# A routed feed-forward layer of a two-layer decoder: three split products per tile against one plain fp32 product, experts summed in one bank

### Which function is being tuned?

```python
def _L0_ffn_ref(x, Wr, br, W1, W3, W2):        # x: layer norm, (2, 512, 128)
    logits = jnp.einsum('bsh,he->bse', x, Wr) + br
    routing_weights, expert_indices = jax.lax.top_k(logits, TOP_K)      # TOP_K = 2 of 8
    routing_weights = jax.nn.softmax(routing_weights, axis=-1)
    c = jnp.sum(jax.nn.one_hot(expert_indices, E, dtype=x.dtype) * routing_weights[..., None], axis=-2)
    gate = jnp.einsum('bsh,ehi->besi', x, W1)  # W1, W3: (8, 128, 256), W2: (8, 256, 128)
    up = jnp.einsum('bsh,ehi->besi', x, W3)
    h = jax.nn.silu(gate) * up
    y = jnp.einsum('besi,eih->besh', h, W2)
    return jnp.einsum('bse,besh->bsh', c, y)
...
x = x + _L0_ffn_ref(_layernorm(x), ...)
x = x + _L1_attn_ref(_layernorm(x), ...)
x = x + _L1_xattn_ref(_layernorm(x), ctx_1024, ctx_1024, ...)
x = x + _L1_ffn_ref(_layernorm(x), ...)        # buf[e, b, slot] <- token; relu; weighted sum back
```

### What was edited?

Gate, up and the slot gather take plain fp32 operands, and the high and low parts go. The routing weight of an expert is spread over 128 partitions by TensorE, and VectorE multiplies nT with it into the up product's input. The down product has W2 as weights and sums all experts of a sequence in one bank, which is kept, transposed back and added once. The norms are signalled tile by tile; wdisp is made when all of disp stands, and its transposes begin at the third step. The second feed-forward's weights are loaded right behind the first's. Banks and places of the self-attention's parts move.

```diff
-DPT_AT = [[(n // NY, n % NY) for n in range(B * NY) if n // 2 == it] for it in range(NY)]
+DPT_FROM = 2
...
-        disp = nc.alloc_sbuf_tensor_at("disp", [P, NT, E1, CAP], F32R, offset=offset_b)
+        disp = nc.alloc_sbuf_tensor_at("disp", [P, NT, E1, CAP], F32, offset=offset_b)
...
-        whi = nc.alloc_sbuf_tensor_at("whi", [P, E0, 2 * I0], F32R, offset=offset_e)
-        wlo = nc.alloc_sbuf_tensor_at("wlo", [P, E0, 2 * I0], F32R, offset=offset_e + 4 * E0 * 2 * I0)
...
-        xhi = nc.alloc_sbuf_tensor_at("xhi", [P, B, S], F32R, offset=offset_t)
-        xlo = nc.alloc_sbuf_tensor_at("xlo", [P, B, S], F32R, offset=offset_t + 4 * B * S)
+        boosted = totals[:, 0:2 * S].rearrange("p (i t) -> p i t", i=2)
+        yT0 = totals[:, 2 * S:3 * S]
...
-            sp.wait_ge(s.gu, C0 * len(UNITS))
+            sp.wait_ge(s.ffn0_in, 16)
...
-            pool.dma_start(whi[:, :, :], ffn0.rearrange("p (e m i) -> p e (m i)", e=E0, m=3)[:, :, 0:2 * I0]).then_inc(s.w_hi, 16)
             add_bias(0, 0)
             add_bias(0, 1)
-            pool.wait_ge(s.ffn0_in, 16)
-            pool.wait_ge(s.w_hi, 16)
-            for e in range(E0):
-                pool.tensor_tensor(wlo[:, e, :], ffn0_sb[:, e, 0:2, :].rearrange("p m i -> p (m i)"), whi[:, e, :], ALU.subtract).then_inc(s.w_lo, 1)
-            for b in range(B):
-                pool.wait_ge(s.x_hi, b + 1)
-                pool.wait_ge(s.nT, LN_AT[LN_F0, b] + 1)
-                pool.tensor_tensor(xlo[:, b, :], seq(nT, b), xhi[:, b, :], ALU.subtract).then_inc(s.x_lo, 1)
             attention(0)
             add_bias(1, 0)
             attention(1)
             add_bias(1, 1)
-            for b in range(B):
-                pool.wait_ge(s.n_hi, b + 1)
-                pool.tensor_tensor(xlo[:, b, :], N[:, b * TPB:(b + 1) * TPB, :].rearrange("p j d -> p (j d)"),
-                                   xhi[:, b, :], ALU.subtract).then_inc(s.n_lo, 1)
+            pool.wait_ge(s.disp, NT)
+            pool.wait_ge(s.pv, 2 * NPAIR)
             for j in range(NT):
-                pool.wait_ge(s.disp, j + 1)
-                if j == 0:
-                    pool.wait_ge(s.pv, 2 * NPAIR)
                 pool.tensor_tensor(
...
-                if k == LN_F0:
-                    act.copy(xhi[:, b, :], bank[7][:, :]).then_inc(s.x_hi, 1)
...
+            def keep_y0(b):
+                act.wait_ge(s.down, E0 * (b + 1))
+                for h in range(2):
+                    act.copy(yT0[:, h * 2 * P:(h + 1) * 2 * P], bank[4][:, h * 2 * P:(h + 1) * 2 * P]).then_inc(s.y0_kept, 1)
...
                     if i == NT + 1:
+                        if l == 0:
+                            act.wait_ge(s.diff, 1)
+                            act.activation(two[:, 1, 0:TPB], two[:, 0, 0:TPB], ACT.Exp).then_inc(s.ediff, 1)
...
-            act.wait_ge(s.diff, 1)
-            act.activation(two[:, 1, 0:TPB], two[:, 0, 0:TPB], ACT.Exp).then_inc(s.ediff, 1)
             for i in range(len(UNITS)):
                 for u in range(C0 * i, C0 * i + C0):
-                    act.wait_ge(s.gu, u + 1)
+                    act.wait_ge(s.gu, 2 * u + 1)
...
-                if i == E0 + 1:
-                    ln_out(LN_ATT, 0)
+                if i == E0:
+                    keep_y0(0)
             act.preload_act_table_set("natural_log_exp_and_others")
             ln_rstd(LN_X1, 0)
+            keep_y0(1)
...
-                    last = dve.tensor_scalar(N[:, b * TPB + j, :], src[:, b * TPB + j, :], moments[:, j, 0:1],
-                                             rstd[:, j:j + 1], ALU.subtract, ALU.mult)
-                last.then_inc(s.normed, 1)
+                    dve.tensor_scalar(N[:, b * TPB + j, :], src[:, b * TPB + j, :], moments[:, j, 0:1],
+                                      rstd[:, j:j + 1], ALU.subtract, ALU.mult).then_inc(s.normed, 1)
...
+                        else:
+                            softmax_two(0)
...
-            softmax_two(0)
-            dve.wait_ge(s.coef, 1)
+            def shared(i):
+                b = UNITS[i][0]
+                dve.wait_ge(s.spread, i + 1)
+                dve.wait_ge(s.nT, LN_AT[LN_F0, b] + 1)
+                dve.tensor_tensor(boosted[:, i % 2, :], seq(nT, b), bank[5][:, :], ALU.mult).then_inc(s.xs, 1)
+            def add_ffn0(b):
+                for h in range(2):
+                    dve.wait_ge(s.y0_back, 2 * b + h + 1)
+                    x2 = X[:, b * TPB + 2 * h:b * TPB + 2 * h + 2, :].rearrange("p j d -> p (j d)")
+                    dve.tensor_tensor(x2, x2, bank[(5 if b else 7) if h else 6][:, h * 2 * P:(h + 1) * 2 * P], ALU.add).then_inc(s.x_ffn, 1)
             residual(0, NPAIR - 1)
+            shared(0)
             dve.wait_ge(s.x_res, NPAIR)
             ln_moments(LN_F0, 1, X)
-            for i in range(len(UNITS) + 1):
-                if i < len(UNITS):
-                    for c in range(C0):
-                        u = C0 * i + c
-                        dve.wait_ge(s.act, u + 1)
-                        if i >= 2:
-                            dve.wait_ge(s.down, i - 1)
-                        dve.tensor_tensor(hid[:, i % 2, c, :], bank[2 * (u % 2) + 1][:, :], gact[:, u % 2, :], ALU.mult).then_inc(s.hid, 1)
-                        if (i, c) == (E0 + 1, 0):
-                            ln_norm(LN_ATT, 0, X)
-                if i >= 1:
-                    b, e = UNITS[i - 1]
-                    dve.wait_ge(s.down, i)
+            for i in range(len(UNITS)):
+                for c in range(C0):
+                    u = C0 * i + c
+                    dve.wait_ge(s.act, u + 1)
+                    dve.wait_ge(s.gu, 2 * u + 2)
                     if i >= 2:
-                        dve.wait_ge(s.x_ffn, i - 1)
-                    for j in range(TPB):
-                        t = b * TPB + j
-                        last = dve.scalar_tensor_tensor(out=X[:, t, :], in0=bank[4][:, j * P:(j + 1) * P],
-                                                        scalar=coef[:, t, e:e + 1], in1=X[:, t, :], op0=ALU.mult, op1=ALU.add)
-                    last.then_inc(s.x_ffn, 1)
+                        dve.wait_ge(s.down, i - 1)
+                    dve.tensor_tensor(hid[:, i % 2, c, :], bank[2 * (u % 2) + 1][:, :], gact[:, u % 2, :], ALU.mult).then_inc(s.hid, 1)
+                    if c == 0 and i + 1 < len(UNITS):
+                        shared(i + 1)
...
+                if i == E0 + 1:
+                    add_ffn0(0)
+                    dve.wait_ge(s.x_ffn, 2)
                     ln_moments(LN_ATT, 0, X)
...
-            dve.wait_ge(s.x_ffn, len(UNITS))
+            attention(0, 3)
+            dve.wait_ge(s.x_att, 1)
+            ln_moments(LN_X1, 0, X)
+            ln_norm(LN_X1, 0, X)
+            add_ffn0(1)
+            dve.wait_ge(s.x_ffn, 2 * B)
...
-                pe.wait_ge(s.normed, i + 1)
                 if i:
                     pe.wait_ge(s.nT, i)
                 if residuals:
                     pe.wait_ge(s.x_res, residuals)
                 for j in range(TPB):
+                    pe.wait_ge(s.normed, TPB * i + j + 1)
...
+            def spread(i):
+                b, e = UNITS[i]
+                pe.wait_ge(s.coef, b + 1)
+                if i:
+                    pe.wait_ge(s.xs, i)
+                for j in range(TPB):
+                    last = mm(bank[5][:, j * P:(j + 1) * P], coef[:, b * TPB + j, e:e + 1].broadcast_to([P, P]), ident)
+                last.then_inc(s.spread, 1)
+            def gate_up(i, c, m):
+                b, e = UNITS[i]
+                u = C0 * i + c
+                if m == 0 and u >= 2:
+                    pe.wait_ge(s.hid, u - 1)
+                if m:
+                    pe.wait_ge(s.xs, i + 1)
+                mm(bank[2 * (u % 2) + m][:, :], ffn0_sb[:, e, m, c * P:(c + 1) * P], boosted[:, i % 2, :] if m else seq(nT, b)).then_inc(s.gu, 1)
+            def down(i):
+                b, e = UNITS[i]
+                pe.wait_ge(s.hid, C0 * (i + 1))
+                if b and e == 0:
+                    pe.wait_ge(s.y0_kept, 2)
+                for c in range(C0):
+                    last = mm(bank[4][:, :], ffn0_sb[:, e, 2, c * P:(c + 1) * P], hid[:, i % 2, c, :],
+                              start=(e == 0 and c == 0), stop=(e == E0 - 1 and c == C0 - 1))
+                last.then_inc(s.down, 1)
+            def back(b):
+                if b:
+                    pe.wait_ge(s.x_att, 1)
+                for h in range(2):
+                    pe.wait_ge(s.y0_kept, 2 * b + h + 1)
+                    if b and h:
+                        pe.wait_ge(s.xs, len(UNITS))
+                    for j in range(2 * h, 2 * h + 2):
+                        last = pe.transpose(bank[(5 if b else 7) if h else 6][:, j * P:(j + 1) * P], yT0[:, j * P:(j + 1) * P], ident)
+                    last.then_inc(s.y0_back, 1)
             pe.wait_ge(s.ffn0_in, 16)
-            for i in range(len(UNITS) + 1):
-                if i < len(UNITS):
```

(170 more changed lines are left out.)

36 lines of the change are left out of this document (2 added, 34 removed).

### Where does the old version spend its time?

The page is one execution under the profiler, slowest core; times in us unless marked ns, Lnnn a source line. Parts: engine busy times, 40 slices in busy tenths (PEclk is TensorE's granted clock), DMA queues, the critical chain, the costliest instruction groups (busy, mean ns, idle before and its releaser), DMA issues.

```text
span 320.1 us, 5396 instructions
## 1 busy us (share of the span) xinstructions
PE 275.7 (86%) x2082; PEld 213.2 (67%) x2082; DVE 190.8 (60%) x509; ACT 138.7 (43%) x255; POOL 59.5 (19%) x74
## 2 busy tenths in 40 slices
PE   7799996689998888999799997787799786789994
PEld 2489874257655567988588886465566454479994
DVE  3349988466566466476644638766576557933332
ACT  2653012247667454362542363266566712154210
POOL 4008880129100100100000000100100014740000
PEclk9999999857999999999999999999799999999999
DMA  7670009000000000000000005700000000000002
GB/s 234 254 303 0 1 2 262 2 2 0 2 0 3 2 0 0 2 0 3 0 0 2 0 3 192 333 2 0 0 2 2 0 2 1 0 2 0 2 1 68
DMA packets 4090, 13.48 MB, mean 42 GB/s; under 512 B 241, under 2 KB 2320, under 8 KB 3680
## 3 DMA queue, kind: packets, MB, share of 16 engines
q1 hardware_dynamic: 2832, 10.66, 8.6%
q0 software_dynamic: 1232, 2.47, 2.8%
HBM read 12.60 MB, written 0.52 MB: 41 GB/s over the span
## 4 chain that ended last, share of the span: by engine, by line
PE 64%; DVE 19%; ACT 8%; issue 5%; DMA 2%; POOL 1%; SPq 0%; DVEq 0%; ACTq 0%; POOLq 0%
PE banks L999 55%; PE banks L1218 5%; DVE stats L617 2%; DVE rowmax L868 2%; DMA X<-in_x 2%; DVE N L632 2%; PE banks L1016 2%; DVE disp L812 2%; DVE region_c L872 1%; PE banks L1423 1%; DVE X L933 1%; ACT region_c L443 1%; DVE moments L621 1%; ACT nT L383 1%; DVE amax L826 1%
## 5 line engine op out<-in xcount | busy, mean ns | idle before, releaser
L999 PE MATMUL banks<-region_a 128*128 128x128 f32 (+2 forms) x316 | 42.1, 284 | 0.5 <-DVE region_a L984 0.5
L999 PEld LDWEIGHTS banks<-region_a 128*128 128x128 f32 x316 | 38.9, 191 | 3.3 <-DVE region_a L984 0.8
L545 ACT ACTIVATE region_a<-banks 128x512 f32<-128x512 f32 x32 | 19.0, 597 | 44.8 <-PE banks L999 44.8
L923 DVE TENSOR_TENSOR region_a<-banks,region_a 128x512 f32<-128x512 f32 x32 | 21.7, 687 | 25.8 <-ACT region_a L545 25.6
L1218 PE MATMUL banks<-early_sb,region_c 128*103 128x128 f32 (+1 forms) x192 | 31.2, 303 | 3.3 <-ACT region_c L443 2.0
L868 DVE TENSOR_REDUCE rowmax<-banks 128x16 f32<-128x1232 f32 x16 | 23.0, 1438 | 17.1 <-PE banks L999 16.9
L999 PEld LDWEIGHTS banks<-region_b,region_a 128*128 128x128 f32 x256 | 30.8, 192 | 3.5 <-issue 2.4
L999 PE MATMUL banks<-region_b,region_a 128*128 128x128 f32 x256 | 31.3, 275 | 1.8 <-DVE X L933 1.8
L1218 PEld LDWEIGHTS banks<-early_sb,region_c 128*103 128x103 f32 (+1 forms) x192 | 25.2, 171 | 10.8 <-issue 4.0
L999 PE MATMUL banks<-xhi,whi 128*128 128x512 f32 x64 | 27.8, 434 | 1.4 <-DVE region_a L923 1.3
L999 PE MATMUL banks<-xlo,whi 128*128 128x512 f32 x64 | 25.3, 395 | 0.0
(11 more groups left out here) (166 smaller groups left out, 463.5 us busy)
## 6 DMA issues: line engine op xcount, KB each, us to landing
region_e<-in_ffn SPq DMA_DIRECT2D x1, 4096.0 KB, 12.6
region_b<-in_ffn SPq DMA_DIRECT2D x1, 3072.0 KB, 10.0
whi<-in_ffn POOLq DMA_DIRECT2D x1, 2048.0 KB, 8.7
work_sb<-in_work SPq DMA_DIRECT2D x1, 1257.0 KB, 10.2
X<-in_x SPq DMA_DIRECT2D x2, 256.0 KB, 4.9
region_a<-in_glamask SPq DMA_DIRECT2D x1, 512.0 KB, 7.7
out<-X SPq DMA_DIRECT2D x2, 256.0 KB, 2.4
early_sb<-in_early SPq DMA_DIRECT2D x1, 448.5 KB, 3.4
```

Of the source, the lines that this page charges most:

```text
L545: act.activation(gact[:, u % 2, :], bank[2 * (u % 2)][:, :], ACT.Silu).then_inc(s.act, 1)
L923: dve.tensor_tensor(hid[:, i % 2, c, :], bank[2 * (u % 2) + 1][:, :], gact[:, u % 2, :], ALU.mult).then_inc(s.hid, 1)
L999: return pe.matmul(o, lhsT=l, rhs=r, start=start, stop=stop, **kw)
```

### What were the times without the change?

| what | value |
|---|---|
| time, median of 3 | 322.25 us (320.43 to 326.38) |
| the profiled execution's own time | 321.92 us |
| its span in the trace | 320.1 us |
| mean granted TensorE clock | 0.973 |
| busy PE, PEld | 275.7 us (86%), 213.2 us (67%) |
| busy DVE, ACT, POOL | 190.8 us (60%), 138.7 us (43%), 59.5 us (19%) |
| chain that ended last | PE 64%, DVE 19%, ACT 8%, issue 5% |

### Faster or slower?

New time over old: 1.0767, so slower.

| | before | after |
|---|---|---|
| median of ten executions | 325.85 us | 347.61 us |
| lowest, highest | 320.43, 329.21 us | 345.81, 350.09 us |
| the profiled execution's own time, its span | 321.92, 320.1 us | 350.18, 348.4 us |
| busy PE | 275.7 us (86%) | 310.3 us (89%) |
| busy DVE, ACT, POOL | 190.8, 138.7, 59.5 us | 181.9, 138.4, 41.5 us |

Slower: ratio 1.0767, 95% interval 1.0699 to 1.0835. The profiled execution of after was slower than each of the ten, that of before near the lower end of its own, so the spans differ by 28.3 us where the medians differ by 21.8.

The account below looks back on a forecast made before the run. TensorE was taken to bound the first feed-forward, which grows by about 19 us; norms and routing give back 6.5 us. 322 + 19 - 6.5 makes about 335 us, range 327 to 342.

Parts of the forecast that it names:

- The unit's price: First feed-forward: a unit's TensorE work goes from 4.58 to 6.0 us, 5.16 for products plus 0.86 for spreading the routing weight.
- about 6 us of waits to go: First feed-forward: VectorE loses four weighted additions per unit, so about 6 us of waits on it vanish.
- 23 + 2 us: First feed-forward: 23 us more over sixteen units, plus 2 us for transposing the last sum back and a later first up product.
- 3.5 us of gain at routing: Router and dispatch: GpSimd's weighted-row work put behind the late dispatch-row builds and the splitting gone, 3.5 us gained.
- The norms: Some eight exposed norms: signalling each normalised tile hides most of the transposes, about 0.4 us each, 3 us gained.

### Why was the prediction right in direction and too small in size?

**Main cause.** The change gives TensorE, which sets the first feed-forward's time, more work: plain fp32 gate and up products, and products that spread the routing weight. Between the profiles of the two kernels that stage grew from 90.8 to 114.7 us, 23.8 of the 28.3 us between the spans (the medians differ by 21.8 us). Two parts of it were run alone. With the routing weight spread for one expert of each sequence instead of eight, the changed kernel's stage fell by 11.9 us (median 335.42 us instead of 347.61); 14 of the 16 spreads were left out, so for all of them an estimate is 16/14 of it, 13.6 us. With only gate and up made plain fp32 products in the kernel before, the stage grew by 8.0 us (median 332.47 us). If the two add up, which no run shows, that leaves 2.2 us for the rest.

**The unit's price: right.** It was forecast that a unit (one expert on one sequence) goes from 4.58 to 6.0 us, by the rate of the opening projections; 6.04 us were measured. The timeline of before, end of a unit whose successor begins at 145.11 us:

```profile
142.71 0.39 PE L999 MATMUL banks<-xhi,whi 128*128 128x512 f32 x1
...
143.41 1.95 PE L999 MATMUL banks<-region_b,region_a 128*128 128x128 f32 x16
```

Three reduced (fp32r) products of one gate or up tile fill 143.41 - 142.71 = 0.70 us. The down product gained nothing from having W2 as weights: its 16 records filled 145.11 - 143.41 = 1.70 us, its 4 records of 512 columns fill 1.72 us now.

The Trainium skill says in "FP8 and Floating Point Precision", section "TensorE Precision Notes", that true fp32 takes 4 passes through the array, while reduced-precision fp32 is truncated as it is read. The trace agrees roughly: 0.86 us a plain product, 0.233 us a product of the reduced form, 3.7 to 1. So three reduced products are cheaper than one plain one, 0.70 against 0.86 us.

**The step that failed in the first feed-forward: "about 6 us of waits to go".** The stage of before was 18 us longer than its sixteen units, and I took a third of that for waits that VectorE's lighter load would free. TensorE's idle time there was 6.3 us in all, and after the change it was still 4.6 us, so 1.7 us went and not 6. Only 1.8 us of the 6.3 had stood before VectorE's weighted additions; 3.1 us had stood before a norm. The rest of the 18 us was work, 84.5 us busy less 73.3 us for the units. The added work was forecast well, 23 + 2 us against 25.5, so the waits are most of what made the stage grow by 23.8 us instead of 19. One wait of 2.64 us stays in front of the self-attention's norm, and here it has a price behind it. The timeline and the windows of after:

```profile
181.18 1.15 PE L1007 MATMUL banks<-early_sb,N 128*128 128x128 f32 x4 [2.64 <-DVE N L617]
182.12 1.92 PE L990 MATMUL banks<-nT,region_b 128*128 128x512 f32 x2
```

```profile
178.40:181.10 2.70, 0.14 (x2) 0.00 (x0) 1.61 (x4) 1.04 (x2) 0.00 (x0) 1.00 0.00 0
181.10:185.10 4.00, 3.92 (x8) 2.03 (x9) 0.70 (x3) 1.20 (x2) 0.00 (x0) 0.57 0.02 4
```

After 2.7 us in which TensorE was busy for 0.14, the granted clock was 0.57, close to the lower level of 1.2 GHz, and a gate product took 1.92 us in place of 1.02. It does not always come so: with half of the slot gather left out, a change far behind this place, the same wait (2.65 us) was followed by the full clock, and the stage took 113.26 us instead of 114.67. The window of that kernel, from the transposes behind the wait on:

```profile
175.85:179.85 4.00, 3.91 (x12) 1.98 (x13) 1.40 (x4) 1.48 (x3) 0.00 (x0) 1.00 0.02 4
```

**The step that failed behind it: 3.5 us of gain at routing.** It was forecast that the router and the dispatch gain 3.5 us, since GpSimd no longer splits the norm and multiplies the weighted slot rows (wdisp) only when all of disp stands. From the norm behind the first feed-forward to the end the kernel before took 119.0 us, the changed one 121.8. The kernel before with only gate and up made plain, which has this part unchanged, took 121.05 us, so the loss is between 0.8 and 2.8 us; a gain of 3.5 us shows in neither comparison. VectorE did gain. Its lines from 265 to 281.7 us in before, and then the same work in after (busy us, mean ns of one, idle before):

```profile
L812 DVE TENSOR_TENSOR disp<-work_sb,slot 128x640 fp32r<-128x640 f32 x8 | 8.3, 1084 | 0.1
...
L754 DVE TENSOR_TENSOR coef<-logits,top 128x32 f32<-128x32 f32 x1 | 1.2, 1174 | 0.0
...
L760 DVE CAST topf<-topi 128x8 f32<-128x8 uint32 x1 | 0.6, 602 | 0.0
```

```profile
L796 DVE TENSOR_TENSOR disp<-work_sb,slot 128x640 f32<-128x640 f32 x8 | 6.1, 820 | 0.1
...
L738 DVE TENSOR_TENSOR coef<-logits,top 128x32 f32<-128x32 f32 x1 | 0.2, 192 | 0.0
...
L788 DVE SCALAR_TENSOR_TENSOR slot<-selh,banks 128x32 f32<-128x32 bf16 x2 | 0.4, 186 | 2.9 <-PE banks L990 2.9
```

With the weighted rows put back beside the dispatch, this late part took 3.0 us more (5.1 us more up to the second feed-forward, 2.1 us less from there on), so the move itself gains about what was forecast. What was put at nothing in the sum is the plain fp32 gather. The gather of a sequence takes TensorE 4.39 us from start to start (297.28 to 301.67 us) where the split one took 2.43 (270.87 to 273.30 us), so the second sequence's slots wait 2.9 us for it (last line above), and the second gather ends 2.5 us behind the last dispatch tile, where it was 0.9 us before. Then the weighted rows come last of all. The timeline of after:

```profile
303.25 3.03 DVE L796 TENSOR_TENSOR disp<-work_sb,slot 128x640 f32<-128x640 f32 x4
304.22 4.54 PE L990 MATMUL banks<-disp,N 128*128 128x320 f32 x16
306.36 9.76 POOL L342 TENSOR_TENSOR region_c<-disp,coef 128x640 f32<-128x640 f32 x8 [51.66 <-DVE disp L796]
...
316.17 0.66 PE L1436 MATMUL banks<-early_sb,region_c 128*128 128x128 f32 x4 [1.35 <-POOL region_c L342]
```

GpSimd needs 9.76 us behind the last dispatch tile, and TensorE waits for it in the middle of the second feed-forward. Leaving out half of the gather started that feed-forward 3.1 us sooner, but the wait for GpSimd grew to 2.37 us, the granted clock fell to 0.61 behind it, and the end came 0.4 us sooner. How much of the late part's loss is the gather and how much the freed GpSimd, which no longer splits the norm and so would begin the weighted rows earlier, was not separated.

**The norms: right.** Signalled tile by tile alone they made the kernel before 1.2% faster (321.61 against 325.9 us), some 4 us where 3 were forecast. In the changed kernel's profile the part ahead of the first feed-forward was none the less 1.65 us longer; there the granted clock was lower. The opening projections in before and then in after:

```profile
8.00:21.30 13.30, 11.11 (x60) 7.70 (x61) 3.79 (x15) 8.77 (x17) 0.61 (x1) 1.00 0.82 324
```

```profile
7.00:22.30 15.30, 13.11 (x60) 8.88 (x61) 3.78 (x15) 9.29 (x17) 0.61 (x1) 0.89 0.79 309
```

Four kernels with the same opening reached the first feed-forward at 106.66, 108.94, 110.56 and 111.91 us, on both sides of the 110.26 us of before, so these 1.65 us cannot be put down to the change. The three executions that the prediction started from were also low: ten gave 325.85 us for the kernel before, not 322.25, which is 3.6 of the 12.6 us by which the measured 347.61 us lies above the forecast 335.

### What carries over to other kernels?

Price a product by its start-to-start time in this very profile: one plain fp32 product of 512 columns cost 0.86 us, three reduced ones 0.70 us, so fewer instructions were more work. Giving work to the engine that sets the time in order to spare a slack one lost here: the spreading took 0.89 us of TensorE a unit to spare VectorE, busy for 52 of the stage's 91 us, its four additions. Before counting on waits to vanish, subtract busy time from the stage's length: 6.3 us was all that there was to win; and where two hand-overs follow one another, look at what the second one waits for once the first is quicker.

### What did the runs show of the hardware?

A VectorE operation of 32 elements on two SBUF inputs took 1174 ns beside GpSimd's multiplications and 192 ns without them. The Trainium skill describes this in "SBUF — State Buffer", section "SBUF: two separate sides": VectorE with two SBUF inputs and a GpSimd operation that reads SBUF take a shared port pair whole, the other waits to the end of the instruction. The trace agrees: one GpSimd multiplication took 1.26 us. But the cast to topf, with a single SBUF input of 8 elements, also took 602 ns there and 171 ns in the kernel after. The two-input case does not cover it, and no run here shows what did.

Kernels whose opening has the same code reached the first feed-forward up to 5.25 us apart, and the stretch from the first feed-forward's end to the second one's start took 81.99 and 84.03 us with the same code. A difference of 2 us between two single profiles in these stretches therefore shows nothing, while the second feed-forward repeated within 0.05 us (37.02, 37.02 and 37.07 us).
